# 23 instead of 24 sorted tiles in the two one-expert layers, and an earlier release for the products ahead of them

**Trace summary.** How to read it: one execution, slowest core, us unless ns; L and a number is a source line. 1 busy time by engine, 2 the same in 40 slices (tenths; PEclk the granted TensorE clock), 3 DMA queues, 4 the chain that set the end, 5 groups by cost and what they waited for, 6 DMA issues and landing times.

```text
span 1085.9 us, 17723 instructions
## 1 busy us (share of the span) xinstructions
PE 933.7 (86%) x5737; PEld 458.4 (42%) x5738; DVE 782.2 (72%) x1815; ACT 728.7 (67%) x1052; POOL 269.0 (25%) x435
## 2 busy tenths in 40 slices
PE   8797933957696999999999999999999999983592
PEld 4366422953342333333333333333333333343592
DVE  5765651654585999999999999999999997232363
ACT  4553621745014898898989889989989898852371
POOL 3700644442692000007200009000000000003442
PEclk9997975988557999999999999999999999995796
DMA  8700091226590000007000008000000000000223
GB/s 239 114 1 1 0 123 50 69 70 174 136 131 6 2 1 2 2 1 77 16 2 1 2 2 89 3 2 1 2 2 1 2 2 2 1 18 22 57 66 92
DMA packets 58172, 43.01 MB, mean 40 GB/s; under 512 B 17776, under 2 KB 50416, under 8 KB 57584
## 3 DMA queue, kind: packets, MB, share of 16 engines
q0 software_dynamic: 28512, 19.87, 13.3%
q1 hardware_dynamic: 29584, 22.17, 8.1%
HBM read 22.14 MB, written 14.72 MB: 34 GB/s over the span
## 4 chain that ended last, share of the span: by engine, by line
PE 75%; POOL 7%; DVE 6%; ACT 4%; DMA 4%; issue 3%; SPq 0%; DVEq 0%; POOLq 0%; ACTq 0%
PE psum L1163 21%; PE psum L1066 14%; PE psum L1151 10%; PE psum L1070 6%; PE psum L359 5%; PE psum L700 4%; PE psum L711 4%; POOL qk_rows L1403 3%; POOL sorted_in L871 3%; ACT probs L1317 3%; PE psum L284 2%; PE psum L311 2%; DMA q_rows<-osb 1%; PE psum L297 1%; DVE stats L237 1%
## 5 line engine op out<-in xcount | busy, mean ns | idle before, releaser
L1317 ACT ACTIVATE probs<-psum 128x1024 f32<-128x1024 f32 x512 | 496.0, 1023 | 83.2 <-PE psum L1151 82.7
L1216 DVE TENSOR_REDUCE maxima<-psum 128x1 f32<-128x512 f32 x768 | 483.6, 684 | 78.5 <-PE psum L1066 78.0
L1066 PE MATMUL psum<-qk_rows 64*128 64x512 f32 x768 | 329.7, 472 | 17.8 <-DMA qk_rows<-k_rows 13.5
L1163 PE MATMUL psum<-probs,VCUR 128*9 128x512 f32 x2048 | 268.4, 596 | 0.0
L1151 PE MATMUL psum<-qk_rows 64*128 64x512 f32 x1024 | 238.5, 424 | 10.3 <-DMA qk_rows<-shift_parts 8.6
L1066 PEld LDWEIGHTS psum<-qk_rows 64*128 64x128 f32 x768 | 138.4, 192 | 188.4 <-DVE maxima L1216 114.2
L1417 POOL DMA_DIRECT2D qk_rows<-shift_parts x32 | 17.9, 575 | 507.9 <-DVE shift_parts L1239 507.9
L1070 PE MATMUL psum<-mid_rows,qk_rows 64*128 64x512 f32 x256 | 131.2, 518 | 0.1
L1151 PEld LDWEIGHTS psum<-qk_rows 64*128 64x128 f32 x1024 | 111.8, 186 | 45.9 <-ACT probs L1317 20.0
L1308 ACT ACTIVATE XN<-psum 128x512 f32<-128x512 f32 x128 | 76.5, 598 | 51.3 <-PE psum L1070 51.3
L284 PE MATMUL psum<-ones 128*128 128x512 bf16 x69 | 28.8, 595 | 86.3 <-DMA sorted_in<-arena,dest 49.7
(11 more groups left out here) (179 smaller groups left out, 796.0 us busy)
## 6 DMA issues: line engine op xcount, KB each, us to landing
qk_rows<-q_rows POOLq DMA_DIRECT2D x128, 32.0 KB, 2.6
qk_rows<-k_rows POOLq DMA_DIRECT2D x16, 256.0 KB, 8.1
sorted_in<-osb SPq DMA_DIRECT2D x2, 1548.0 KB, 15.9
arena<-sorted_in SPq DMA_DIRECT2D x48, 64.5 KB, 1.8
W<-w SPq DMA_DIRECT2D x1, 2048.0 KB, 8.8
XT<-y_rows SPq DMA_DIRECT2D x8, 256.0 KB, 3.7
k_rows<-osb SPq DMA_DIRECT2D x4, 512.0 KB, 5.7
qk_rows<-zero_rows POOLq DMA_DIRECT2D x16, 128.0 KB, 2.9
```

What stands on the lines that cost most here:

```text
L1066: nc.tensor.matmul(max_bank(u, at), queries, KS[rows_of(j, KFULL), at_k:at_k + BANK], start=True, stop=True).then_inc(s["max_raw"], 1)
L1163: mm = nc.tensor.matmul(bank(7)[32 * j:32 * j + VC, :], vcur[:, kt, n // NC * GH + j, :], probs[:, slot * BANK:(slot + 1) * BANK], start=( ...
L1216: nc.vector.tensor_reduce(maxima[:, to:to + 1], max_bank(u, at), AX.X, ALU.max).then_inc(s["max_read"], 1)
L1317: nc.scalar.activation(probs[:, slot * BANK:(slot + PAIR) * BANK], bank(first % SCORE_BANKS, PAIR), ACT.Exp, scale=SCALE).then_inc(s["exp_ ...
```

**Old kernel.**

- median of 3 runs: 1084.24 us (1081.65 to 1085.27)
- the profiled execution: 1087.64 us, its span 1085.9 us
- fourth layer, first scatter of rows issued / first W1 product / last W2 product issued: at 158.5 / 184.4 / 231.8 us
- sixth layer, first scatter of rows issued / first W1 product / last W2 product issued: at 993.0 / 1018.5 / 1065.6 us
- TensorE busy, whole span: 933.7 us (86%)
- ScalarE / VectorE / GpSimd busy: 728.7 (67%) / 782.2 (72%) / 269.0 (25%) us
- mean granted TensorE clock: 0.906 of full speed

**Task.**

```python
def _L1_ffn_ref(x, Wr, br, W1, b1, W2, b2):          # D = 128, E = 8, H = 512
    route_logits = jnp.einsum('bsd,de->bse', x, Wr) + br
    routing_weights = jax.nn.softmax(route_logits, axis=-1)
    selected_expert = jnp.argmax(routing_weights, axis=-1)
    out = jnp.zeros_like(x)
    for e in range(num_experts):
        h = jax.nn.gelu(jnp.einsum('bsd,dh->bsh', x, W1[e]) + b1[e], approximate=False)
        y = jnp.einsum('bsh,hd->bsd', h, W2[e]) + b2[e]
        out = jnp.where((selected_expert == e)[..., None], y, out)
    return out
...
x = x + 0.5 * _L1_ffn_ref(_layernorm(x, axis=-1), ...)
x = x + _L1_attn_ref(_layernorm(x, axis=-1), ...)
x = x + 0.5 * _L1_ffn_ref(_layernorm(x, axis=-1), ...)
```

**Change tried.** The number of sorted tiles, NT, goes from 24 to 23. Eight experts with 2048 rows in all never fill more than 23 tiles when each expert's rows are rounded up to whole tiles. The pipeline's unrolled head shrinks by one tile, its loop keeps four passes of four tiles, and SyncE loads tiles 20 to 22 after its loop. The last three scatters of rows count on a semaphore of their own, shared by the two layers, as is the one for the bias load. TensorE waits for 13 scatters ahead of the eight products of ones; SyncE still waits for all 16 ahead of its loads.

```diff
-NT = N // P + E
+NT = N // P + E - 1
...
+LAST_ROWS = 3
...
+        bias_in, last_rows_scattered = sem("bias_in"), sem("last_rows_scattered")
...
         def sorted_steps(eng, step):
-            for j in range(6):
+            for j in range(5):
                 step(j, j % 4, True, j)
-            with eng.Fori(0, (NT - 8) // 4) as i:
-                for j in range(6, 10):
+            with eng.Fori(0, (NT - 7) // 4) as i:
+                for j in range(5, 9):
                     step(i * 4 + j, j % 4, False, None)
             for j in range(NT - 2, NT + 1):
                 step(j, j % 4, True, j)
...
# top1_tensor
-            pe.wait_ge(s["rows_scattered"], 16 * T)
+            pe.wait_ge(s["rows_scattered"], 16 * (T - LAST_ROWS))
             warm_up(8)
             pe.wait_ge(s["xs_in0"], 16)
...
# top1_gpsimd
             for t in range(T):
+                scattered = s["rows_scattered"] if t < T - LAST_ROWS else last_rows_scattered
                 nc.gpsimd.indirect_dma_start(sorted_in[s["k"]], bass.IndirectOffsetOnAxis(dest[:, t:t + 1], 0),
-                                             rows[:, t, :], None).then_inc(s["rows_scattered"], 16)
+                                             rows[:, t, :], None).then_inc(scattered, 16)
...
# top1_sync
-            sp.dma_start(B2, b21.partition_broadcast(P)).then_inc(s["bias_in"], 16)
-            sp.wait_ge(s["rows_scattered"], 16 * T)
+            sp.dma_start(B2, b21.partition_broadcast(P)).then_inc(bias_in, 16)
+            sp.wait_ge(s["rows_scattered"], 16 * (T - LAST_ROWS))
+            sp.wait_ge(last_rows_scattered, 16 * LAST_ROWS * nth_top1(s))
...
             with sp.Fori(1, NT // 4) as i:
                 for u in range(4):
                     sp.wait_ge(s["t1_done"], i * 4 + (u - 3))
                     sp.wait_ge(s["tokens_ready"], i * 4 + (u - 3))
                     sp.dma_start(XS_IN[u], rows[bass.ds(i * (4 * P) + u * P, P), :]).then_inc(xs_in[u], 16)
+            for j in range(NT // 4 * 4, NT):
+                sp.wait_ge(s["t1_done"], j - 3)
+                sp.wait_ge(s["tokens_ready"], j - 3)
+                sp.dma_start(XS_IN[j % 4], rows[j * P:(j + 1) * P, :]).then_inc(xs_in[j % 4], 16)
             for u in range(4):
-                sp.wait_ge(s[f"ys_out{u}"], 16 * (NT // 4))
+                sp.wait_ge(s[f"ys_out{u}"], 16 * len(range(u, NT, 4)))
```

More of the change, by code:

```diff
@@ L189, in layer_sems @@
             if kind == "top1":
-                names += ["rows_scattered", "bias_in", "t1_done", "xs_ready", "tokens_ready", "pool_steps", "w1_ready", "b2_ready", "h_done",
+                names += ["rows_scattered", "t1_done", "xs_ready", "tokens_ready", "pool_steps", "w1_ready", "b2_ready", "h_done",
                           "bias_done", "gelu_done", "y_done", "y_ready", "added"]
@@ L855, in top1_scalar @@
             act.wait_ge(w_top1, 16 * 5)
-            act.wait_ge(s["bias_in"], 16)
+            act.wait_ge(bias_in, 16 * nth_top1(s))
             weights_out(0, 0)
```

**Forecast.** TensorE was taken to set the pace where the change acts. Savings of 3.8 us (tiles) and 3.2 us (products), minus 1.0 us (clock), made 6.0 us less: 1084.24 to 1078.2 us, range 1074.8 to 1081.6 us.

**After the run.** The kernel needs nearly the same time, 0.44% less.

| | before | after |
|---|---|---|
| median | 1085.32 us (1081.65 to 1089.29, 20 runs) | 1081.43 us (1075.07 to 1084.28, 20 runs) |
| ratio to before | | 0.9956, 95% interval 0.9940 to 0.9973 |
| span of the profiled execution | 1085.9 us | 1080.4 us |

A forecast was written before the change was run, and what follows sets the result against it.

The forecast's parts named there:

- TensorE sets the pace: Steady part of each one-expert layer: TensorE alone bounds it, so one tile less saves 1.9 us a layer, 3.8 us together.
- The products of ones leave the path: Ahead of sorted tile 0: released earlier, products end before its load lands, saving 1.6 us a layer, 3.2 us together.
- The clock takes back 0.5 us in each layer: First tiles after the products: the clock may rise late or fall back, costing 0.5 us a layer, 1.0 us together.
- The strongest way to the other side: Both layers' first tiles: idle gap undoes the clock's rise, costing about 4 us each, giving 1085.2 us; no separate chance.

**Why the forecast held in direction and range, and which term was mis-sized.**

The kernel before computes 24 sorted tiles in each one-expert layer and starts its eight products of ones once all 16 scatters of rows have landed; the changed one computes 23 and starts them after the 13th. The kernel before took 1085.32 us, the changed one 1081.43 us (ratio 0.9956, 0.9940 to 0.9973, or 4.8 us less; 3.9 us between the medians). **The main cause is the removed sorted tile.** Measured from the transpose at which the pipeline has become steady to the landing of the last result, each layer went from 48.07 and 47.88 us to 45.85 and 45.67 us, 4.4 us in all. With the tile alone removed, and the products of ones waiting for all 16 scatters as before, the two stages lost 4.2 us and the kernel measured 3.0 us less (ratio 0.9972, 0.9954 to 0.9990). With the earlier release alone and 24 tiles it measured no difference (ratio 0.9995, 0.9975 to 1.0015), and its two stages were 0.5 us longer.

The forecast was 6.0 us less, 1078.2 us, as 3.8 us for two tiles, plus 3.2 us because TensorE no longer holds up tile 0, minus 1.0 us for the clock, with a range of 1074.8 to 1081.6 us. The result lies 0.2 us inside that range. The forecast started from 1084.24 us, the median of three runs, where 20 runs gave 1085.32. That it came out inside is owed to the tile: the earlier release was counted on for 2.2 us once the clock was paid, and the stages show 0.3 us for it. Point by point:

- *TensorE sets the pace, and a tile less saves 1.90 us in each layer.* The step held, a little small: 2.2 us in each. Over the four 24-tile stages traced, the remaining tiles took 47.88 to 48.07 us; over the ten 23-tile stages, 45.67 to 46.01 us. The steady tile still takes 1.9 us. The extra 0.3 us of each layer lies where the pipeline's loop goes from one pass to the next: there a tile took up to 2.25 us before and up to 2.18 us after, over the same four passes. Why those seams were shorter is open.
- *The products of ones leave the path, and the load of tile 0 becomes the last wait, for 1.6 us in each layer.* This held in mechanism and nearly in size. From the issue of the last scatter to tile 0's turn it went from 5.84 and 5.60 us to 4.26 and 4.37 us: 2.8 us together, where 3.2 were counted. In the fourth layer tile 0 had been turned 1.7 us after it landed, not 1.9 us.
- *The clock takes back 0.5 us in each layer.* This is the term that was mis-sized. It took back 1.5 us in the fourth layer and 1.0 us in the sixth, 2.5 us together, nearly all of the 2.8 us: from tile 0's turn to the steady transpose went from 4.68 and 4.41 us to 6.21 and 5.38 us. The forecast named the idle time between the products and the first tile (1.9 us by its count, 2.1 and 2.5 us measured), but priced what it does to the clock at a third to a half of what it cost. In the fourth layer the granted clock did not rise from the products at all: it stood at 0.50 for 6 us of tile work, and the first two groups of eight W1 products took 2.08 and 1.92 us instead of 1.29 and 1.06. In the sixth it rose to 1.00 in the products, fell back 3.0 us after they ended, with only one transpose of 0.33 us between, and rose again 3.4 us later.
- *The strongest way to the other side, in which the clock costs more than both parts give, at 1085.2 us.* Its mechanism was there, at less than a third of its price: 8.0 us were put on it, 2.5 measured.

That the idle time is what cost the clock is shown from three sides. With the eight products taken out of the changed kernel altogether, the two stages were 0.15 us longer and the clock rose, counted from the last scatter's issue, 0.3 to 0.4 us later: followed by 2 us of nothing, the products were worth next to nothing. With the same eight products released by the 15th scatter instead of the 13th, so that they end just after tile 0 lands, the stages were 1.6 us shorter than the changed kernel's, and the ratio to before was 0.9942 (0.9924 to 0.9960). With 16 products from the 13th scatter on, reaching past the landing, they were 2.2 us shorter, ratio 0.9919 (0.9893 to 0.9945); 1.9 us of that lie in the fourth layer and 0.3 us in the sixth, where the clock rose only 6.0 us after the products' start. In these two kernels the steady transpose came 8.64 to 9.51 us after the last scatter's issue, in the changed kernel 10.47 and 9.75 us after it. Of the ratio with 16 products only the 2.2 us can be put down to the filled gap; 3.2 us more of that execution's lead lie ahead of the fourth layer's first scatter.

What stays open: the share of the release in the time as measured. By time alone it may be anything from 2.7 us less to 1.6 us more; that it is near zero rests on the stages, where four traced with the late release took 10.01 to 10.52 us up to the steady transpose (mean 10.25), and four with the early one, both with eight products, 9.75 to 10.67 us (mean 10.30). By the ratios the kernel with the tile alone removed was 1.7 us slower than the changed one, where the stages show 0.5 us; the intervals overlap. That the release by the 15th scatter beats the one by the 13th rests on the stages too, as the intervals of their ratios overlap. Each stage was traced in one execution.

**What to carry to other kernels.**

Let products that only raise TensorE's clock run into the real work without a pause; here, releasing them 3.8 us earlier, with 2.1 to 2.5 us of idle time behind them, let the first tile start 2.8 us earlier, the two layers together, and cost 2.5 us of slow tiles. So time their end by what the real work waits for (the landing of its load), not only their start, and read the granted clock over the first microseconds of real work rather than over the products. An empty unit of work in a pipeline that one engine bounds is worth at least its period there: one sorted tile less saved 2.2 us a layer, where the steady period is 1.9 us. The 0.3 us beyond it lay where the loop goes from pass to pass, for a reason that is open.

**What the runs showed of the hardware.**

- The time from the start of the products of ones (512 columns each) to the rise from 0.50 to 1.00 is not fixed: 2.9 us in the sixth layer before (products from 1014.64, rise at 1017.6), 4.5 us in the fourth layer before and 4.2 us there with 16 products, and 6.0 us in the sixth layer with 16 products, where TensorE was busy throughout. The Trainium skill, TensorE: Matmul & The Clock Gate, What's actually happening, says that the slow stretch is run-variable, one kernel having measured 6, 11 or 14 slow matmuls; by that, the traces agree that it varies: a slow product follows the other at 0.43 us, so about seven of them ran before the rise in the sixth layer before, and about ten and fourteen in the two layers of the kernel with 16 products.
- A clock that has risen can be lost while TensorE is busy. In the sixth layer before it fell from 1.00 to 0.50 at 983.4 us, amid the router's 32 products of 8 columns (981.12 to 985.83), and in the third layer of the kernel with the release by the 15th scatter at about 102.0 us, 0.3 us behind the last of them, with the next products already running. Both times TensorE was busy for all of the microsecond before. In the third layer, which the change leaves alone, the 32 products took 6.83 us in the executions of before and after and 4.08 us with the release by the 15th scatter. In the latter the clock stood at 1.00 from 99 to 101 us, in the changed kernel's at 0.50 from 97 to 105 us. It is one place where executions come apart, by 2.75 us here, ahead of any change, as much as the effects looked for here, which is why the stages were measured from an event of their own.
